# Attention walk: leaky ReLU and maximum formed by TensorE in PSUM, one VectorE operation in place of three

**Profile.** One profiled execution on the slowest core, in us unless ns is written; L12 is line 12 of the kernel. 1 busy time (PEld: TensorE's weight loads), 2 busy tenths in 40 slices (PEclk: granted clock), 3 DMA queues, 4 the chain that ended last, 5 costly groups with the idle time before them and its releaser, 6 DMA issues. The chain is left out here.

```text
span 4343.1 us, 88599 instructions
## 1 busy us (share of the span) xinstructions
PE 3132.5 (72%) x16197; PEld 2451.0 (56%) x16198; DVE 2720.6 (63%) x7982; ACT 1477.9 (34%) x3632; POOL 2517.0 (58%) x2504
## 2 busy tenths in 40 slices
PE   2666776765999954899267740999999999834782
PEld 1444443443777743898266640767676777634782
DVE  5333333333788876455779982677777777786555
ACT  1333333333555532565122210222222222212561
POOL 3777777775445436233047765777777777526341
PEclk6777778777999965899699985899999999955996
DMA  5333333333000023232420001333333333223346
GB/s 185 104 105 105 105 105 105 104 105 121 8 13 14 14 64 131 86 97 80 141 53 3 3 3 31 97 98 97 97 97 97 97 97 98 78 61 127 112 125 213
DMA packets 260085, 377.75 MB, mean 87 GB/s; under 512 B 94738, under 2 KB 194343, under 8 KB 259756
## 3 DMA queue, kind: packets, MB, share of 16 engines
q0 software_dynamic: 105312, 262.64, 21.2%
q1 hardware_dynamic: 154700, 114.32, 9.4%
HBM read 295.16 MB, written 81.08 MB: 87 GB/s over the span
## 5 line engine op out<-in xcount | busy, mean ns | idle before, releaser
L458 POOL DMA_INDIRECT att_rows<-projected,att_picked x782 | 781.6, 999 | 316.9 <-issue 223.0
L563 PE MATMUL agg_part<-agg_rows,agg_hot 128*128 x1760 | 682.1, 528 | 320.7 <-ACT agg_rows L513 144.5
L458 POOL DMA_INDIRECT agg_rows<-normed,agg_picked x782 | 745.2, 953 | 283.0 <-issue 216.8
L563 PEld LDWEIGHTS agg_part<-agg_rows,agg_hot 128*128 128x128 f32 x1760 | 402.7, 253 | 599.8 <-issue 548.6
L513 ACT ACTIVATE agg_rows<-agg_rows,agg_group_weight 128x256 f32<-128x256 f32 x782 | 354.9, 501 | 667.8 <-DMA agg_rows<-normed,agg_picked 667.8
L535 DVE TENSOR_TENSOR sums<-sums,agg_part 128x257 f32 x440 | 186.6, 424 | 630.9 <-PE agg_part L563 629.4
L2366 PE MATMUL att_part<-att_weighted,att_hot 128*128 128x260 f32 x1760 | 494.6, 404 | 0.2 <-DVE att_weighted L2314 0.2
L1496 POOL DMA_INDIRECT results<-mix_experts_result,mix_experts_result_id x220 | 213.8, 972 | 373.3 <-DVE mix_experts_result L1588 339.4
L2314 DVE TENSOR_TENSOR att_weighted<-att_rows,att_weighted 128x512 f32<-128x512 f32 x440 | 306.1, 696 | 175.0 <-issue 175.0
L2349 PEld LDWEIGHTS att_ps_logit<-att_table,att_hot_turned 128*128 128x128 f32 x1760 | 241.9, 192 | 269.0 <-issue 267.8
L2370 PE MATMUL att_ps_warm<-att_warm,att_ident 128*128 128x512 f32 x880 | 365.1, 496 | 0.0
(11 more groups left out here) (364 smaller groups left out, 6817.4 us busy)
## 6 DMA issues: line engine op xcount, KB each, us to landing
mix_experts_rows<-slots SPq DMA_DIRECT2D x110, 258.0 KB
mix_sum_got<-results SPq DMA_DIRECT2D x28, 896.0 KB
agg_rows<-normed,agg_picked POOLq DMA_INDIRECT x782
att_rows<-projected,att_picked POOLq DMA_INDIRECT x782
projected<-attention_sums SPq DMA_DIRECT2D x7, 910.0 KB
nodes<-x SPq DMA_DIRECT2D x7, 896.0 KB, 12.5
normed<-nodes SPq DMA_DIRECT2D x7, 896.0 KB, 5.5
conv_x_in<-x SPq DMA_DIRECT2D x49, 128.0 KB
```

Of the source, the lines that this page charges most:

```text
L458: pool.indirect_dma_start(rows[:, half * U + u, g, 0:width], None, source, bass.IndirectOffsetOnAxis(picks.picked[:, at, u * GE + g:u * GE ...
L563: last_mm = pe.matmul(part[u % 2][:, :], hot[:, u % HOT, g, :], rows[:, ds(place, 1), g, :].rearrange("p o d -> p (o d)"), start=(g == 0), ...
```

**Old kernel.**

| | before |
|---|---|
| median of 3 runs | 4346.43 us (4345.36 to 4347.86) |
| profiled execution | 4344.95 us, span 4343.1 us |
| granted TensorE clock, mean over the span | 0.846 |
| busy over the span | PE 3132.5 us (72%), DVE 2720.6 (63%), ACT 1477.9 (34%), POOL 2517.0 (58%) |
| attention walk, first to last start of its spread products (L2349) | 2706.1 to 3785.6 us, 440 steps |
| one-hot (L2286), mean of one | 421 ns |
| add source logits, leaky ReLU, subtract maximum (L2294, L2300, L2306) | 163, 163, 155 ns |
| weigh the rows (L2314), add to the sums (L2328) | 696, 425 ns |
| copy of the source logits on ScalarE (L2268) | 209 ns |
| gather (L458), mean of one; idle before them, of 782 | 999 ns; 316.9 us, of it issue 223.0 |
| product of zeros (L2370), mean of one, two a step | 496 ns |

**Reference program.**

```python
h = (x @ W).reshape(N, H, C)                  # H = 4 heads, C = 64
a_src = jnp.einsum('nhc,hc->nh', h, att_src)
a_dst = jnp.einsum('nhc,hc->nh', h, att_dst)
e = jax.nn.leaky_relu(a_src[src] + a_dst[dst], negative_slope=0.2)
m = jax.ops.segment_max(e, dst, num_segments=N)
p = jnp.exp(e - m[dst])
denom = jax.ops.segment_sum(p, dst, num_segments=N)
alpha = p / (denom[dst] + 1e-16)
out = jax.ops.segment_sum(alpha[:, :, None] * h[src], dst, num_segments=N)
```

**Patch.** VectorE builds a table of two differences per node once, (logit - maximum) and (slope * logit - maximum). In each step TensorE spreads both, and two more products add the gathered source logits to them in PSUM, once with the identity and once with slope times the identity. VectorE then takes the larger of the two. ScalarE's copy of the source logits goes, and one of two products of zeros.

```diff
-            def bring_source(s, u, ring):
-                place = tables.place_of(act, s)
-                needed = tables.groups_needed(act, s)
-                act.wait_ge(landed, needed)
-                after(act, source_added, s - 1)
-                act.activation(source[:, u % 2, :, :], rows[:, ds(place, 1), :, D:W1H].rearrange("p o g h -> p (o g) h"),
-                               ACT.Copy).then_inc(source_brought, 1)
...
-            steps(act, (1, 2, 3), (copy_turned, bring_source, exponent))
+            steps(act, (1, 3), (copy_turned, exponent))
...
-            def add_source(s, u, ring):
+            def bend(s, u, ring):
                 dve.wait_ge(logit_ready, s + 1)
-                dve.wait_ge(source_brought, s + 1)
-                dve.tensor_tensor(z[:, u % 2, :, :], source[:, u % 2, :, :], ps_logit[u % 2][:, :, 0:H], ALU.add
-                                  ).then_inc(source_added, 1)
-
-            def bend(s, u, ring):
-                dve.wait_ge(source_added, s + 1)
-                zz = z[:, u % 2, :, :]
-                dve.scalar_tensor_tensor(out=zz, in0=zz, scalar=SLOPE, in1=zz, op0=ALU.mult, op1=ALU.max
-                                         ).then_inc(bent, 1)
-
-            def subtract_maximum(s, u, ring):
-                dve.wait_ge(bent, s + 1)
-                zz = z[:, u % 2, :, :]
-                dve.tensor_tensor(zz, zz, ps_logit[u % 2][:, :, H:2 * H], ALU.subtract).then_inc(z_ready, 1)
+                dve.tensor_reduce(z[:, u % 2, :, :], ps_logit[u % 2][:, :, :].rearrange("p g (k h) -> p g h k", k=2), AX,
+                                  ALU.max).then_inc(z_ready, 1)
...
-            dve.tensor_copy(table[:, :, 0, :], a.attention[:, :, :]).then_inc(table_ready, 1)
-            dve.wait_ge(table_ready, 3)
-            dve.tensor_tensor(table[:, :, 1, :], a.attention[:, :, :], table[:, :, 0, :].bitcast(F32), ALU.subtract
+            dve.tensor_scalar(slope_ident[:, :], a.ident[:, :], SLOPE, None, ALU.mult).then_inc(table_ready, 1)
+            of_node, top = a.attention[:, :, 0:H], a.attention[:, :, H:2 * H]
+            dve.tensor_tensor(differences[:, :, 0:H], of_node, top, ALU.subtract).then_inc(differences_ready, 1)
+            dve.scalar_tensor_tensor(out=differences[:, :, H:2 * H], in0=of_node, scalar=SLOPE, in1=top, op0=ALU.mult,
+                                     op1=ALU.subtract).then_inc(differences_ready, 1)
+            dve.wait_ge(differences_ready, 2)
+            dve.tensor_copy(table[:, :, 0, :], differences[:, :, :]).then_inc(table_ready, 1)
+            dve.wait_ge(table_ready, 4)
+            dve.tensor_tensor(table[:, :, 1, :], differences[:, :, :], table[:, :, 0, :].bitcast(F32), ALU.subtract
                               ).then_inc(table_ready, 1)
...
-            steps(dve, (0, 6, 3, 6, 3, 4, 3),
-                  (one_hot, find_tile, add_source, add, bend, weigh, subtract_maximum))
+            steps(dve, (0, 6, 3, 6, 4), (one_hot, find_tile, bend, add, weigh))
...
             def spread(s, u, ring):
                 j = tables.tile_of(pe, s)
+                place = tables.place_of(pe, s)
                 pe.wait_ge(turned_copied, s + 1)
 
                 after(pe, z_ready, s - 1)
                 for g in range(GE):
                     for k in range(2):
                         mm = pe.matmul(ps_logit[u % 2][:, g, :], hot_turned[:, u % 2, g, :],
-                                       table[:, ds(j, 1), k, :].rearrange("p o d -> p (o d)"), start=k == 0,
-                                       stop=k == 1)
+                                       table[:, ds(j, 1), k, :].rearrange("p o d -> p (o d)"),
+                                       start=g == 0 and k == 0, stop=False)
+                needed = tables.groups_needed(pe, s)
+                pe.wait_ge(landed, needed)
+                for k, times in enumerate((a.ident, slope_ident)):
+                    mm = pe.matmul(ps_logit[u % 2][:, :, k * H:(k + 1) * H], times[:, :],
+                                   rows[:, ds(place, 1), :, D:W1H].rearrange("p o g h -> p (o g) h"), start=False,
+                                   stop=k == 1)
                 mm.then_inc(logit_ready, 1)
...
-                for n in range(2):
+                for n in range(1):
                     pe.matmul(ps_warm[:, :], ident[:, :], warm[:, :], start=True, stop=True)
```

More of the change, by code:

```diff
@@ L2195, in attend @@
         table = st.sbuf("table", [P, NT + 1, 2, 2 * H], mybir.dt.float32r)
-        source = st.sbuf("source", [P, 2, GE, H])
+        differences = st.sbuf("differences", [P, NT + 1, 2 * H])
+        slope_ident = st.sbuf("slope_ident", [P, P])
         warm = st.sbuf("warm", [P, 2 * D], mybir.dt.float32r)
@@ L2205, in attend @@
         gathers_begun, table_ready, hot_ready, turned, turned_copied, logit_ready, \
-            source_added, bent, z_ready, p_ready, rows_weighted, landed, freed, source_brought, \
+            z_ready, p_ready, rows_weighted, landed, freed, differences_ready, \
             product_ready, added = (st.sem(n) for n in (
                 "gathers_begun", "table_ready", "hot_ready", "turned", "turned_copied", "logit_ready",
-                "source_added", "bent",
-                "z_ready", "p_ready", "rows_weighted", "landed", "freed", "source_brought",
+                "z_ready", "p_ready", "rows_weighted", "landed", "freed", "differences_ready",
                 "product_ready", "added"))
@@ L2368, in product @@
                 mm.then_inc(product_ready, 1)
-                for n in range(2):
+                for n in range(1):
                     pe.matmul(ps_warm[:, :], ident[:, :], warm[:, :], start=True, stop=True)
-            pe.wait_ge(table_ready, 4)
+            pe.wait_ge(table_ready, 5)
             pe.wait_ge(tables.loaded, tables.count)
```

**Forecast.** TensorE's sequencer was taken to bound the walk's step: three loads, 2.1 us, plus 0.55 of issue make 2.65 against 2.44. 440 x 0.21 = 92 us more, less some filling, gave 4430 us, range 4290 to 4530.

**Outcome.** New time over old: 1.1676, so slower.

The kernel became slower: 5072.84 us median (5071.08 to 5076.86, 4 runs) against 4345.90 us (4334.97 to 4347.86, 4 runs), ratio 1.1676, 95% interval 1.1662 to 1.1690. That is 727 us more, over 8 times the forecast loss of 84.

What follows compares the result with a forecast made beforehand.

Steps and rivals of the forecast that it cites:

- forecast loss of 84: Whole kernel: 4430 us predicted, from 92 us more in the attention walk less some filling; slower had chance 0.58.
- the product of zeros counted as a pure saving of about 0.3 us a step: TensorE in the attention walk: one 512-column product listed among the work removed, about 0.3 us.
- its clock may also fall, which would add more: TensorE in the walk: with a lower busy share its granted clock may fall below 1.00; no size given.
- Three register loads a step on TensorE's sequencer hold the step: Attention walk: three loads of 0.7 us and 0.55 for issuing fifteen products make 2.65 a step, above 2.44.
- The predicted gap of 0.4 between the spread and the new products: TensorE in each walk step: one register load stands there, so it idles some 0.4 us, within a 2.55 sum.
- VectorE's order sets the step, and 0.3 less of it may bring up to 55 us: Walk: loads cost less, VectorE's relief counts, down to GpSimd's 1.29 a gather, 4291 us; faster had chance 0.34.

**Why the prediction was wrong.**

**Main cause of the loss.** The change removed one of two products of zeros a step, and with it TensorE's full clock. The walk went from a granted clock of 1.00 to 0.50. Shown both ways: the kernel before with only that product, whose result nobody reads, removed took 4708 us against 4345 at 0.50 through the whole walk; the changed kernel with it put back took 4686 us (387 less than 5073), at 0.94 to 1.00 once released. The remaining 365 us of the changed kernel over 4708 are put down to the two new products at 0.50, 0.42 and 0.43 us a step on a TensorE that is not idle, with the turn 0.02 shorter: 440 x 0.83 = 365. That half is read from the timelines; no run took the new products out alone. With the product of zeros back and one of the three register loads moved off TensorE as well, the changed kernel took 4344 us, and the whole loss was gone.

**The step that failed: the product of zeros counted as a pure saving of about 0.3 us a step.** Its price in time was read from its row, and its effect on the clock was left to one sentence ("its clock may also fall, which would add more") with neither a price nor a share of the range. The range ended at 4530 us for that reason. Rows at the lower clock were at hand. At the very start of the walk of the kernel before, TensorE ran at 0.50, a step of 3.72 us with both products of zeros and no wait:

```profile
2716.86 0.85 PE L2349 MATMUL att_ps_logit<-att_table,att_hot_turned 128*128 x4
2717.57 0.49 PE L2358 MATMUL att_ps_hot<-att_ident,att_hot 128*128 128x128 f32 x2
...
2719.36 1.42 PE L2370 MATMUL att_ps_warm<-att_warm,att_ident 128*128 128x512 f32 x2
2720.58 0.85 PE L2349 MATMUL att_ps_logit<-att_table,att_hot_turned 128*128 x4
```

From start to start they give 1.22 us for the two products of zeros and 0.71 for the spread's four short passes. Half of the first less and as much as the second more make an estimate of 3.82 us a step, 1.38 more than the 2.44 at the full clock, and about 610 us in 440 steps; 727 were measured. The estimate is short because one product of zeros fewer took off 0.43 and not 0.61, and the new products cost 0.85 and not 0.71.

**The clock was tied to the busy share, and that was the wrong reading.** The prediction said that the clock may fall with "a lower share of busy TensorE". It did fall, but the share went the other way: it was 0.92 before and is 1.00 after. The Trainium skill, "TensorE: Matmul & The Clock Gate", Part 1 (The HAM clock gate), sets the clock by "how busy the PE has been recently", with the full clock for a busy engine. This trace does not agree if busy is read from the profile's PE column: it shows 200.00 us busy of 200 at 0.50 in every such window of the walk from 2900 us on. One more product of 512 columns a step brought the clock back, with the PE column then at 172.69 us of 200, and the kernel before with two more register loads and both products of zeros kept 1.00 at 157.06 of 200. So the PE column did not tell which kernel got the full clock; why one product of zeros more or less does so is not shown.

**Three register loads a step on TensorE's sequencer hold the step: right as a mechanism, hidden in the changed kernel, and mis-sized.** The prediction gave three loads of 0.7 us and the issue of the rest, one after another, as a step of 2.65 us. In the changed kernel at 0.50 they cost nothing that shows, since TensorE was busy 200.00 of 200 us. At the full clock they are the second brake: put alone into the kernel before, the two extra loads took it from 4348 to 4608 us; moving one of three to ScalarE, with both products of zeros in place, took the changed kernel from 4686 to 4344 us. Against the 2.65 forecast the steps measured 3.0 and 3.1 us, and 3.05 and 3.22 in the mean of the walk, as every eighth step is about half a microsecond longer. A load was 0.7 as forecast; the issue of the rest was given 0.55 in all, but the loads start 1.1, 0.8 and 1.1 apart, so that what stands between them takes about 0.9 in all. What of this is issuing, address arithmetic or waiting was not told apart. The Trainium skill, "DMA: Bandwidth & Descriptors", Latency and other measured facts, gives about 600 ns as the floor of a tensor_load; the trace agrees, with 0.6 from the load's start to its check, of which the load's own record is only 0.3. The predicted gap of 0.4 between the spread and the new products was there (0.40) once the clock was back.

**VectorE's order sets the step, and 0.3 less of it may bring up to 55 us: not seen.** With both brakes off, all of VectorE's savings remained (busy 129 us of 200 against 146), and the kernel took 4344.4 us against 4348.3, no change within the interval of 0.9984 to 1.0003. TensorE, with four passes a step more, was then 200.00 of 200 us busy; the gathers kept their rate, 147 in 200 us. The trace of that kernel points at TensorE as what holds the step: its timeline has no gap in 2.40 us, from 2900 to 3700 us VectorE waited 116.7 us for its product and ScalarE 627.3 us for its turn, and GpSimd itself waited 46.6 us for free places. No run separated TensorE from GpSimd, which has little time left. Nor was the changed kernel tried with one product of zeros and two loads; the kernel before with one product of zeros, which has one load and no gaps, was held at 0.50 and makes the full clock unlikely there.

**What to carry to other kernels.**

A product that only keeps the clock up is part of the balance and not spare work: before removing it, price the stage at the lower clock, from rows where the same code ran at it, and give that case a real share of the forecast. A register load took its engine's sequencer 0.7 us here, in a row with everything else that it issues; count the loads of a step, and put them on the engine with idle time (ScalarE here). When an operation moves to TensorE to relieve another engine, look at what the receiving engine pays at the clock that will then be granted.

**What the runs showed of the hardware.**

- The granted clock can stay at its lower level, 0.50, for 1,800 us while the profile shows TensorE busy all the time from the eighth microsecond on: the kernels with one product of zeros a step, and 11 or 15 passes in all, were held there, those with two or three products of zeros were not.
- The clock fell back soon after a burst of 64 products had released it (1.00 until 2750 us, 0.50 from 2760), so in that run, taken once, the steady work and not the start decided the clock.
- At the full clock a third product of 512 columns a step, in the changed kernel with its three register loads, cost no time (3.19 against 3.22 us a step in the mean). Two loads added to the kernel before cost 260 us, and one load fewer in the changed kernel, with two products of zeros, saved 342: TensorE's sequencer was the limit there.
- The new products' passes of eight columns, each with its weight load, took 0.11 us from start to start at the full clock and 0.21 at the lower one.
